# Two graph networks on one core: where the second network's masked exponentials are turned

## The diff under test

The exponentials are kept only for each row's own graph (64 columns instead of 128), so ScalarE takes each tile in two halves of 64 partitions. GpSimd multiplies them, not yet turned, by row-wise masks of 64 columns into a new tile `MS`; the masks now come from the adjacency matrix as it stands, times constant triangles that GpSimd makes once at the start of the second network. VectorE turns `MS` into `EM` in pieces of 32 by 32, by eight transposes for an instance, in the place where it masked before; `EM` is set to zero once. TensorE's four transposes for an instance are gone, and the scores wait for the exponentials instead of for `EM`.

```diff
...
-    def __init__(self, nc, ctx, next_weights):
+    def __init__(self, nc, ctx, next_weights, adj):
         def sb(name, shape, dt=F32):
...
+        self.adj_rows = adj.rearrange("(g t q) i j -> g (q i) t j", q=2, t=GT)
...
 def network0(nc, core, x, x_t, adj, adj_t, w_left, w_right, w_lin_t, b_lin, ln_a, ln_b, mid, out):
...
-            blocks(A[0], atg[0], core.next_a_in)
+            sp.dma_start(A[0][:, :, 0:NODES], core.adj_rows[0]).then_inc(core.next_a_in, 16)
...
-def network1(nc, core, carried_over, x, adj_t, b_upper, b_self, b_lower, ln_w, ln_b, out):
+def network1(nc, core, carried_over, x, b_upper, b_self, b_lower, ln_w, ln_b, out):
...
-        AM = [sb(f"am{g}", [P, 3, GT, P]) for g in range(PAIR)]
+        AM = [sb(f"am{g}", [P, 3, GT, NODES]) for g in range(PAIR)]
+        SIDES, MS = sb("sides", [P, 3, GT, NODES]), sb("ms", [P, 2, GT, NODES])
...
-        E = sb("e", [P, GT, P])
+        E = sb("e", [P, GT, NODES])
...
-        ES, DG = sb("es", [P, GT, P]), sb("dg", [P, GT])
+        ES, DG = sb("es", [P, GT, NODES]), sb("dg", [P, GT])
...
-        ht_hi, u_parts, hlo_done, u_full, z_done, et_full = (
-            sem(n) for n in ("ht_hi", "u_parts", "hlo_done", "u_full", "z_done", "et_full"))
+        ht_hi, u_parts, hlo_done, u_full, z_done, ms_done = (
+            sem(n) for n in ("ht_hi", "u_parts", "hlo_done", "u_full", "z_done", "ms_done"))
...
+        HALF = NODES // 2
...
-        atg = adj_t.rearrange("(g t q) i j -> g q i t j", q=2, t=GT)
...
         def _(sp):
             def load_a(step, g):
-                for q in range(2):
-                    sp.dma_start(A[g][q * NODES:(q + 1) * NODES, :, q * NODES:(q + 1) * NODES],
-                                 atg[step * PAIR + g][q]).then_inc(a_in[g], 16)
+                sp.dma_start(A[g][:, :, 0:NODES], core.adj_rows[step * PAIR + g]).then_inc(a_in[g], 16)
...
             def load_x(step, g):
...
             def score_parts(it, l, g, first=False):
...
-                pe.wait_ge(em_done, it * INST + (l * PAIR + g + 1))
+                if not first:
+                    pe.wait_ge(z_done, it * INST + (l * PAIR + g))
...
-
-            def turn(it, l, g):
-
-                pe.wait_ge(z_done, it * INST + (l * PAIR + g + 1))
-                for t in range(GT):
-                    last = pe.transpose(high[:, t], E[:, t, :], ident[:, :])
-                last.then_inc(et_full, 1)
...
             def project(it, l, g, t, which=(UPPER, LOWER, SELF)):
...
-                        project(it, l, g, 0)
-                        turn(it, l, g)
-                    else:
-                        project(it, l, g, 0, (UPPER,))
-                        turn(it, l, g)
-                        project(it, l, g, 0, (LOWER, SELF))
+                    project(it, l, g, 0)
...
-                    ins = act.activation(E[:, t, :], high[:, t], ACT.Exp, scale=TEMPER, bias=NT[:, t:t + 1],
-                                         accum_out=Z[g][:, t:t + 1])
+                    for q in range(2):
+                        own = slice(q * NODES, (q + 1) * NODES)
+                        ins = act.activation(E[own, t, :], high[own, t, own], ACT.Exp, scale=TEMPER, bias=NT[own, t:t + 1],
+                                             accum_out=Z[g][own, t:t + 1])
...
             def deviations(it, l, g):
...
-            def carry_wait(k):
-
-                pool.tensor_tensor(scratch2[:, k, :], mhalf[:, :], mhalf[:, :], ALU.mult)
-
             def masks(it, g):
...
-                    pool.wait_ge(em_done, it * INST + (PAIR + g + 2 - INST))
-                pool.wait_ge(a_in[g], (it + 1) * 32)
-                carry_wait(g)
-                for m, (op, sign) in enumerate(((ALU.is_gt, 1), (ALU.is_gt, -1), (ALU.is_equal, 1))):
-                    ins = pool.affine_select(out=AM[g][:, m], in_=A[g][:, :, :], compare_op=op, fill=0.0, base=0,
-                                             pattern=[[0, GT], [-sign, P]], channel_multiplier=sign)
+                    pool.wait_ge(es_done, it * INST + (PAIR + g + 2 - INST))
+                pool.wait_ge(a_in[g], (it + 1) * 16)
+                for m in (UPPER, LOWER, SELF):
+                    ins = pool.tensor_tensor(AM[g][:, m], A[g][:, :, 0:NODES], SIDES[:, m], ALU.mult)
...
+
+            def make_sides():
+
+                whole = MS[:, :, :, :].rearrange("p s t j -> p (s t j)").rearrange("p (m j) -> p m j", j=P)
+                pool.memset(whole[:, 3, :], 1.0).then_inc(made, 1)
+                pool.wait_ge(made, 2)
+                for m, (op, sign) in ((UPPER, (ALU.is_gt, -1)), (LOWER, (ALU.is_gt, 1)), (SELF, (ALU.is_equal, 1))):
+                    pool.affine_select(out=whole[:, m:m + 1, :], in_=whole[:, 3:4, :], compare_op=op, fill=0.0, base=0,
+                                       pattern=[[0, 1], [-sign, P]], channel_multiplier=sign).then_inc(made, 1)
+                pool.wait_ge(made, 5)
+                for q in range(2):
+                    own = slice(q * NODES, (q + 1) * NODES)
+                    for t in range(GT):
+                        pool.tensor_tensor(SIDES[own, :, t, :], whole[own, 0:3, own], whole[own, 0:3, own], ALU.mult).then_inc(made, 1)
+                pool.wait_ge(made, 5 + 2 * GT)
...
             def split_x(it, g):
...
-            def diagonal(it, l, g):
+            def masked(it, l, g, first=False):
...
+                pool.wait_ge(z_done, n + 1)
+                if not first:
+                    pool.wait_ge(em_done, n + 1)
+                for side in (UPPER, LOWER):
+                    ins = pool.tensor_tensor(MS[:, side], E[:, :, :], AM[g][:, side], ALU.mult)
+                ins.then_inc(ms_done, 1)
...
-                pool.wait_ge(z_done, n + 1)
...
             def split_p(it, l, g):
...
-                        diagonal(*ahead)
+                        masked(*ahead)
...
+            make_sides()
...
-            diagonal(0, 0, 0)
+            masked(0, 0, 0, first=True)
...
         def _(dve):
...
-            dve.memset(scratch[:, 5:6], 0.0).then_inc(em_done, 1)
...
-            def mask_exp(it, l, g):
+            def turn_masked(it, l, g):
...
-                if l == 0:
-                    dve.wait_ge(a_free[g], it + 1)
...
-                dve.wait_ge(et_full, n + 1)
-                for side in (UPPER, LOWER):
-                    ins = dve.tensor_tensor(EM[:, side], high, AM[g][:, side], ALU.mult)
+                dve.wait_ge(ms_done, n + 1)
+                turned = EM[:, :, :, :].rearrange("p s t i -> p (s t) i")
+                rows = MS[:, :, :, :].rearrange("p s t j -> p (s t) j")
+                for q in range(2):
+                    first, second = (slice(q * NODES + a * HALF, q * NODES + (a + 1) * HALF) for a in range(2))
+                    dve.transpose(turned[first, :, first], rows[first, :, 0:HALF])
+                    dve.transpose(turned[second, :, second], rows[second, :, HALF:NODES])
+                    dve.transpose(turned[second, 0:GT, first], rows[first, 0:GT, HALF:NODES])
+                    ins = dve.transpose(turned[first, GT:2 * GT, second], rows[second, GT:2 * GT, 0:HALF])
...
             def diagonal(it, l, g):
...
-                    mask_exp(it, l, g)
+                    turn_masked(it, l, g)
...
+            dve.memset(EM[:, :, :, :], 0.0).then_inc(em_done, 1)
+            dve.wait_ge(em_done, 1)
...
 def program(nc, a, mid, x1, out):
...
-        core = Core(nc, ctx, (a["L1_gnn_Wl"], a["L1_gnn_Wr"], a["L1_gnn_Ws"]))
+        core = Core(nc, ctx, (a["L1_gnn_Wl"], a["L1_gnn_Wr"], a["L1_gnn_Ws"]), a["adj"])
...
-        network1(nc, core, carried_over, x1, a["adj_t"], a["L1_gnn_bl"], a["L1_gnn_bs"], a["L1_gnn_br"],
+        network1(nc, core, carried_over, x1, a["L1_gnn_bl"], a["L1_gnn_bs"], a["L1_gnn_br"],
...
```

## The program it belongs to

```python
def layer(h, params):                      # second network, two layers
    u = jnp.einsum('bid,bjd->bij', h, h) / temper
    a = jax.nn.softmax(u, axis=-1)
    delta = a * adjacency_matrix
    attn = delta / (jnp.sum(delta, axis=-1, keepdims=True) + 1e-10)
    hl = h @ wl.T + b_l
    hs = h @ ws.T + b_s
    hr = h @ wr.T + b_r
    diag_a = jnp.diagonal(attn, axis1=1, axis2=2)
    ctx = einsum('bij,bjd->bid', attn * upper, hl) + diag_a[..., None] * hs + einsum('bij,bjd->bid', attn * lower, hr)
    mean = ctx.mean(-1, keepdims=True)
    var = ctx.var(-1, keepdims=True)
    o = (ctx - mean) / jnp.sqrt(var + LN_EPS) * g + beta
    return (jax.nn.relu(o), None)
...
x = _layernorm(x + first_network(x, adj))
x = _layernorm(x + second_network(x, adj))
```

## Baseline

| what | value |
|---|---|
| time, median of 3 runs | 1702.68 us (1702.52 to 1704.36) |
| the profiled execution: its own time | 1704.43 us |
| the profiled execution: its span | 1702.5 us |
| granted TensorE clock over the span | 0.991 of full speed |
| TensorE matmul busy | 1668.2 us (98%) |
| VectorE busy | 1356.1 us (80%) |
| ScalarE busy | 731.3 us (43%) |
| GpSimd busy | 954.2 us (56%) |
| TensorE busy from 1200 to 1300 us | 99.90 of 100 us |
| VectorE busy from 1200 to 1300 us | 84.17 of 100 us |

### Its profile

How to read it: one execution, slowest core, us unless ns; L and a number is a source line. 1 busy time by engine, 2 the same in 40 slices (tenths; PEclk the granted TensorE clock), 3 DMA queues, 4 the chain that set the end, 5 groups by cost and what they waited for, 6 DMA issues and landing times.

```text
span 1702.5 us, 31075 instructions
## 1 busy us (share of the span) xinstructions
PE 1668.2 (98%) x9566; PEld 1573.5 (92%) x9566; DVE 1356.1 (80%) x3109; ACT 731.3 (43%) x1657; POOL 954.2 (56%) x965
## 2 busy tenths in 40 slices
PE   9999999999999999999799999999999999999995
PEld 7889988989989888989799999999999999999995
DVE  5777787777777777777878888988888888888877
ACT  4343343334334343344344454444454454454543
POOL 5364454546445354445465756657566665656654
PEclk9999999999999999999899999999999999999998
DMA  7222322222321322323421130311404014140201
GB/s 229 78 81 81 97 83 77 77 80 80 99 77 59 99 80 80 95 89 86 121 66 20 57 63 19 85 13 55 62 29 84 4 55 62 37 80 0 69 7 38
DMA packets 210311, 117.11 MB, mean 69 GB/s; under 512 B 156496, under 2 KB 204112, under 8 KB 210256
## 3 DMA queue, kind: packets, MB, share of 16 engines
q1 hardware_dynamic: 193360, 110.13, 25.0%
q10 hardware_dynamic: 16896, 6.29, 1.7%
HBM read 78.64 MB, written 37.75 MB: 68 GB/s over the span
## 4 chain that ended last, share of the span: by engine, by line
PE 32%; DVE 7%; issue 5%; POOL 4%; ACT 2%; DVEq 0%; POOLq 0%; ACTq 0%
PE core_bank L1133 22%; PE core_bank L1145 6%; POOL n_hl L1338 2%; DVE core_o L1511 2%; PE core_u L1105 2%; PE core_bank L1091 1%; DVE n_hb L1462 1%; DVE core_o L1488 1%; DVE core_o L1523 1%; POOL n_ht L1332 1%; ACT n_hs L1229 1%; PE core_u L1125 1%; DVE n_hs L1462 1%; PE core_u L1114 1%; DVE core_o L1538 1%
## 5 line engine op out<-in xcount | busy, mean ns | idle before, releaser
L1133 PE MATMUL core_bank<-core_w,n_ht 128*128 128x384 f32 x3456 | 617.7, 338 | 0.0
L1133 PEld LDWEIGHTS core_bank<-core_w,n_ht 128*128 128x128 f32 x3456 | 598.8, 188 | 0.0
L355 PE MATMUL core_bank<-n_ht,core_w 128*128 128x512 f32 x1728 | 420.0, 398 | 4.0 <-DVE core_w L653 2.4
L355 PEld LDWEIGHTS core_bank<-n_ht,core_w 128*128 128x128 f32 x1728 | 323.9, 189 | 84.1 <-DVE n_ht L698 6.6
L1338 POOL TENSOR_TENSOR n_hl<-n_hb,n_hl 128x384 fp32r<-128x384 f32 x256 | 271.4, 1081 | 71.4 <-ACT n_hl L1250 71.4
L596 POOL TENSOR_TENSOR n_hl<-n_hb,n_hl 128x384 fp32r<-128x384 f32 x128 | 119.5, 944 | 260.6 <-ACT n_hl L462 260.6
L1250 ACT ACTIVATE n_hl<-n_hb 128x384 fp32r<-128x384 f32 x256 | 128.3, 521 | 201.9 <-DVE n_hb L1462 200.2
L378 PE MATMUL core_bank<-core_w,n_ht 128*128 128x384 f32 x1152 | 210.9, 337 | 0.0
L378 PEld LDWEIGHTS core_bank<-core_w,n_ht 128*128 128x128 f32 x1152 | 200.1, 188 | 2.8
L446 ACT ACTIVATE n_n<-core_bank 128x512 fp32r<-128x512 f32 x192 | 112.9, 593 | 198.5 <-PE core_bank L355 198.5
L703 DVE TENSOR_TENSOR n_n<-core_bank,n_n 128x512 fp32r<-128x512 f32 x192 | 124.5, 686 | 76.7 <-ACT n_n L446 71.2
(11 more groups left out here) (149 smaller groups left out, 2287.6 us busy)
## 6 DMA issues: line engine op xcount, KB each, us to landing
n_f<-in_x_t SPq DMA_DIRECT2D x48, 256.0 KB, 3.0
core_x<-in_x SPq DMA_DIRECT2D x16, 768.0 KB, 4.5
mid<-core_o SPq DMA_DIRECT2D x64, 192.0 KB, 1.9
x<-core_o SPq DMA_DIRECT2D x16, 768.0 KB, 3.7
core_x<-x SPq DMA_DIRECT2D x16, 768.0 KB, 4.5
n_xb<-x SPq DMA_DIRECT2D x60, 192.0 KB, 5.0
out<-core_o SPq DMA_DIRECT2D x15, 768.0 KB, 3.6
n_staging<-mid SPq DMA_DIRECT2D x32, 192.0 KB, 3.9
```

What stands on the lines that cost most here:

```text
L355: last = pe.matmul(ps[:, :], lhsT=W[l][side][a][:, k, c * P:(c + 1) * P], rhs=HT[g][b][:, k, :], start=(k == 0 and j == 0), stop=(k == KC ...
L1133: last = pe.matmul(ps[:, 0:D], lhsT=HT[g][:, a, c, t * P:(t + 1) * P], rhs=W[l][m][b][:, c, :], start=(c == 0 and j == 0), stop=(c == KC - ...
```

## Timing with the edit

Change in run time: +1.8%.

The kernel takes 1734.61 us (median of 4 runs, 1733.29 to 1735.41) where it took 1703.09 us beside it: a ratio of 1.0183 (95% interval 1.0166 to 1.0201), slower by 31.5 us. The forecast was 1697 us, in a range of 1690 to 1707.

What follows compares the result with a forecast made beforehand. The prediction took TensorE's instructions to bound the second network: -11.5 us for removed transposes, +4 for waits at k = 0 and +2 at the start gave -5.5 us, so 1697 us, range 1690 to 1707.

Steps and rivals of the forecast that it cites:

- what bounds the kernel: Second network: TensorE is busy nearly without a gap, so time is the sum of its instructions unless a wait appears.
- the removed turns come off: TensorE, second network: four transposes fewer for each of 32 instances, 0.36 us an instance, 11.5 us off in all.
- the wait: TensorE before the combine in some seven k = 0 instances: about 0.6 us each, 4 us in all.
- The turn was taken as 1536 columns: VectorE, each instance: eight transposes priced at 2.05 us against 1.27 us of masking, 0.8 us more ahead of the split.
- The extreme that the prediction gave as its rival: VectorE: 0.68 us per transpose whatever its columns, 5.4 us for eight; TensorE waits 4 us each k = 0; about 1725 us; slower 0.18.
- The slack was read as 0.58 us: Instance k = 0: split ends at 1179.54 us, combine starts at 1180.12; this slack of 0.58 us goes.
- GpSimd and ScalarE: Each instance: GpSimd's multiplications grow by about 1 us, ScalarE's exponentials by about as much; both have idle time there.
- the start: Start of the second network: making the triangles and zeroing the tile costs about 2 us, an estimate.
- The sum: Whole kernel: -11.5 for removed turns, +4 for waits, +2 for the start, -5.5 us in all, so 1697 us.

## Review

### Why the prediction was wrong

**The main cause.** Once a step, the combine of the instance k = 0 (layer 1 of the first group) waits for a chain that begins with the combine before it and runs through VectorE's sums, its normalisation and its masked exponentials to the split on ScalarE and GpSimd. Before the change TensorE came to that combine only 0.58 us after the split. The change put two pieces of VectorE time into the chain, and TensorE then waited up to 3.6 us there, seven times. The first is the turn: 3.04 us for the 1.27 us of masking. With the eight transposes cut to one block each (1.71 us), which leaves most exponentials unturned, the kernel took 1708.18 us instead of 1734.61. The second is a stand of about 2.75 us behind each back jump of VectorE's loop. With that loop written out, so that there was no jump, the kernel took 1722.72 us. With both edits it took 1696.22 us, 0.33% less than the kernel before beside it.

In one pass of the trace, counted from the combine before, the split ended 4.63 us later than before the change. VectorE's sums began 1.17 us later; the stand, less what VectorE made up behind it, added 1.63 us up to the turn; the turn added 1.77 us and the split behind it 0.06 us. The slack took 0.35 us of this, and the combine of k = 0 began 4.28 us later.

**Right: what bounds the kernel, and that the removed turns come off.** The prediction read TensorE's instructions as the time and put a turn at 0.36 us. Between combines with no wait, the change gained 0.43 us (25.57 to 25.14 us). The step was slightly mis-sized; over 32 instances it is 14 us instead of 11.5.

**Right in place, wrong in size: the wait.** This is the step that failed. The prediction named the combine of k = 0 and its number of about seven, and forecast a wait of 0.6 us each, 4 us in all. It was up to 3.6 us each and 21.9 us in all. Four terms were wrong or absent:

- The turn was taken as 1536 columns at the rate of one transpose of 512 columns, 2.05 us. It took 3.04 us. A piece of 32 columns took 0.21 us, of 128 columns 0.30 us and of 256 columns 0.44 us: about 0.17 us of every piece does not depend on its length. The one row of 512 columns could not separate the two parts, and eight pieces pay the fixed part eight times. The extreme that the prediction gave as its rival, 0.68 us for any piece or 5.4 us in all, was right in direction and further off in size. Its wait of 4 us in each k = 0 and its time of about 1725 us lay nearer to what was measured by luck: it had the turn too long and no stand.
- The stand behind the back jump was not in the prediction at all. The change makes VectorE's pass 24 instructions longer. The kernel before, with 24 tiny memsets added on VectorE and nothing else, showed the same stand of 2.73 to 2.92 us and the same 22 instruction fetches in the middle of the network, where it had had none, and took 1714.01 us, 12 us more. The Trainium skill, in "Runtime: NRT & Kernel Launch", section "Instruction fetch mechanics", says that prefetch is sequential and that a taken branch to code no longer held stalls the engine until it is fetched. The trace agrees: 0.21 us behind the branch before, about 2.75 us after, and no stand where the loop is left or written out.
- The sums began late: 2.72 us after the end of the last combine instead of 1.55 us. Of these 1.17 us, 0.75 us is lateness that came round through the instance before: the later split in k = 3 holds up GpSimd, whose next results then end later, and VectorE waits for one of them before it starts the sums. The other 0.42 us is a short instruction of VectorE just ahead of the sums. It took 0.69 us instead of 0.16 us wherever GpSimd's new multiplication of the masks (0.71 us) began just before it, and 0.16 us in the one place without that multiplication. With both edits the first part was gone and the sums began 1.96 us after the combine; 0.6 to 0.8 us of wait was left in each k = 0.
- The slack was read as 0.58 us. Where the combine waits, it begins 0.22 to 0.23 us behind the end of the split, so only 0.35 us of it could be used up.

**Not foreseen: what a wait costs beyond itself.** Behind a wait of 3.6 us the six matmuls of a combine took 1.99 us instead of 1.23 us, and the pairs of short ones behind them 0.52 us a pair instead of 0.33 us. The granted clock from 860 us to the end of the network was 1.00 before and 0.98 after, with 34 us at the lower of its two levels (2.4 and 1.2 GHz), in seven stretches, one at each wait. An estimate from this: half of that time, 17 us, is lost. With VectorE's loop written out it was 31 us, with the short transposes 10 us, and with both edits, where the waits were at most 0.8 us, none. So about 12 us of what the short transposes gave back is the clock (the same estimate). The forecast had no such term; it stands beside 25 us of waits.

**Right in the main: GpSimd and ScalarE.** The prediction said that their extra work would fit into idle time. With masks and halves as in the change, but no stand and a short turn, the time was below that of the kernel before; they are not the main cause. GpSimd's multiplications do reach the chain, by the 0.42 us above. **Wrong and harmless: the start.** Two microseconds, which no row gave, were set aside for making the triangles and zeroing the tile; the first combine of the second network started at 863.9 us after and 864.7 us before.

**The sum.** It was -11.5 + 4 + 2 = -5.5 us. By the starts of the combines, the seven steps into k = 0 lost 27.0 us, those behind it, with the slower clock in them, 11.0 us, and the other sixteen gained 7.0 us: 31 us, against 31.5 us measured.

What is not settled: how many instructions VectorE's loop may hold before the stand appears. 369 records in a pass were without it and 393 with it; nothing between was tried. Nor is it settled when the clock falls: it fell behind six of seven waits of 2.0 to 2.25 us with the loop written out, and behind three of five of 2.3 us with the short transposes, where most of `EM` is zero; no run tried these apart. And no run separates whether it was GpSimd's new operation or its new place in time that made VectorE's short instruction longer.

### What to carry to other kernels

Before moving work from the busiest engine to another, find the chain with the least slack that the other engine feeds, and price the new work on it by pieces of the size that will run: a row of one long instruction hides the fixed part that many short ones pay. Count what the edit adds to an engine's loop body too: a few instructions more can bring a refill at every back jump, which shows as an idle gap at the loop's end that the profile puts down to an engine long done. And when TensorE bounds a kernel and begins to wait, add the slower matmuls behind the wait to the price; here that was an estimated 17 us beside 25 us of waits.

### What the runs showed of the hardware

- Transposes on 32 partitions follow one another every 0.21 us for 32 columns, 0.31 us for 128 and 0.45 us for 256: 1.0 to 1.1 ns a column and about 0.18 us besides. Three transposes of 128 partitions and 512 columns took 1.88 us in all, 0.60 us apart. The Trainium skill, in "Vector Engine (DVE) Microarchitecture Reference", section "Measured stream behaviour on trn2", gives 1.0417 ns a column and about 75 ns an instruction for operations with one or two sources. The slope agrees. An estimate with the page's slope leaves a fixed part of 0.60 - 0.53 = 0.07 us for the long transposes, which agrees too; for the pieces it is over twice as large, and there the measurement decides. Whether the 32 partitions or the short runs in a piece cause it was not tried.
- In the profiled executions, none of the five waits of TensorE of 1.2 to 1.4 us, in the kernel before with the memsets, brought a stretch at the lower clock; 11 of 14 waits of 1.8 to 2.3 us brought one, and all five of 3.6 us did.
